# Last six attention groups of a transformer layer kernel put in another order

## The chip, the cores and the metric

The kernel runs on one core of one Trainium2 chip. The metric is the device time of one launch in microseconds (us). The engines are TensorE (PE), VectorE (DVE), ScalarE (ACT), GpSimd (POOL) and SyncE (SP), which only issues DMAs here. Each engine works through its own instructions in the order in which they are written and waits on semaphores.

## The reference

One layer over 4 sequences of 512 tokens, width 256: causal attention with 32 query heads of 8 elements that share 8 key/value heads, then a mixture of experts with 16 experts, 4 per token, and a shared expert; a layer norm behind each.

```python
q, k, v = rope(x @ Wq), rope(x @ Wk), x @ Wv          # k, v repeated 4 times
attn = softmax(where(causal, -inf, q @ k.T) / sqrt(8)); ctx = attn @ v
x = layernorm(x + swapaxes(ctx).reshape(b, t, D) @ Wo)
scores = sigmoid(x @ gate_w.T)                         # 16 experts in 4 groups
idx = top_k(scores * (the 2 best groups by their maximum), 4)
w = scores[idx] / scores[idx].sum()
y = sum over the 4 of w * (silu(x @ W1[e].T) * (x @ W3[e].T)) @ W2[e].T
z = (silu(x @ Ws1.T) * (x @ Ws3.T)) @ Ws2.T
x = layernorm(x + y + z)
```

## The kernel before

The launch has four stages. First the projections and the rotation. Then attention in 32 groups, s = 8 b + g, one for each sequence b and key/value head g; each group has 4 query heads. Then the shared expert over all 2048 tokens (24 units). Then 79 tiles of 128 token rows, gathered by expert, through the routed experts, and the final sum and norm.

**One attention group.** The scores are computed twice. A first pass ("S1 tiles", `s1_tile`, banks S1P) only gives VectorE the row maxima (L1263). It runs five groups ahead and is used up in group 25, so that from group 26 on (`S1_LAST` = 26) there is nothing of it to fill TensorE's time with. The second pass makes the transposed scores S^T, six tiles a group (`s2_tile(s, k)`, k = 0 to 5, into two banks S2P in turn; a tile waits until ScalarE has taken the exponential out of the bank two tiles ago). ScalarE writes exp(S^T) to ATT (`exps`, L684). GpSimd zeroes what is above the diagonal (L577), once for each of the four key tiles kt, and writes V beside a one (L574). `pv(s, kt)` multiplies (L896) and adds up in bank PVP. When all four have run, PVP is copied to PVS (L718 on ScalarE up to group 25, L1338 on VectorE from 26 on), TensorE transposes it into bank MIS (L999), and VectorE divides (L1340, L1341) and counts up `norm_done`. `exps` of the next group for a key tile waits for this group's `pv` of that tile. The S^T tiles 0, 1 and 2 of the next group are issued inside this group (`ahead(0)` to `ahead(2)`).

**Work beside the attention.** When a sequence is done, its output goes through Wo (`oproj`, four pieces, L1023), the residual (`residual`, L1350), the statistics, a rough 1/std on ScalarE (`rough`), a Newton step on GpSimd (`deviation`), the norm (`normalise`, L1376), transposes of pairs of token tiles (`transpose_pair`, L1035, copied out by `copy_pair`), the router's 16 columns of logits (`logits`, L1045), `scores` on ScalarE, `choose` (the top four by 21 small VectorE steps, mask MB), `weigh` (4 steps), `places` (a prefix sum by matmuls with MB, L1054 and L1058) and `place` (4 VectorE steps that write PU, the row each token goes to). `ROUTES` are the portions of this: three sequences of 4 token tiles, then the last sequence in two halves of 2 tiles, HALF (tiles 12, 13) and TAIL (14, 15). GpSimd sends the 64 pieces of rows (4 for each token tile) to their expert's region with indirect DMAs (`send_row`, L551), 16 of them inside groups 21 to 31, the other 48 behind the attention. `beside(s, i)` says what VectorE does behind the i-th maximum of group s while there are S1 tiles; for groups 26 to 31 `group` on VectorE has a list by hand, all of it ahead of the group's PVS copy.

**The shared stretch.** `unit_h(u)` (L1098, bank HP[u % 2]) waits for VectorE's product of unit u - 2 (`units`, L1531); `unit_y` (L1117) gives the output. Between the units lie what is left of the routing, and the tables of the routed stage, which SyncE waits for (`tabs_ready`) before it writes the padding rows. It then waits until all rows are in and fetches the tiles (L433).

**keep_warm** multiplies nothing of use into PVP, ahead of the attention.

## Time and profile before

| | us |
|---|---|
| median of 3 runs | 719.79 |
| lowest, highest | 714.74, 722.31 |
| the profiled execution | 719.98 |
| its span | 718.2 |
| groups 26 to 31 in it | 349.77 to 413.82 |
| end of attention to first tile of the routed stage | 413.82 to 489.77 |

The span is from the first to the last instruction of the execution that was profiled; 1.8 us lie around it. The granted clock of TensorE is given as a share of 2.4 GHz: 1.00 is the upper of its two levels and 0.50 the lower, a value between them is a stretch with both.

### The profile page before, as it was taken

The numbers are of one execution on the slowest core, as the hardware profiler recorded it, in microseconds if no ns is written. First come the engines' busy times: TensorE is split into PE (matmuls) and PEld (weight loads), VectorE is DVE, ScalarE is ACT, GpSimd is POOL, SyncE is SP. The second block draws the span as 40 slices with busy tenths as digits, with TensorE's granted clock in tenths as the row PEclk, the third lists the DMA queues.
The fourth block names the chain that finished last, engine by engine and source line by source line (L and its number), as shares of the span: only waits on it lengthen the run. The fifth ranks groups of instructions, "written<-read, shape, count | busy, mean of one in ns | idle before, by whom it ended". The sixth has DMA issues, their size and how long they took to land.

```text
span 718.2 us, 13381 instructions
## 1 busy us (share of the span) xinstructions
PE 649.7 (90%) x4160; PEld 399.5 (56%) x4160; DVE 450.3 (63%) x1229; ACT 284.8 (40%) x488; POOL 348.1 (48%) x480
## 2 busy tenths in 40 slices
PE   8999899999999998999897788999999999999930
PEld 4586334444445444544243367786777777777720
DVE  3498788877877789686736257524555555555515
ACT  2422546654665455564634422111222222222215
POOL 6495223322432223453533457761666666666654
PEclk9998999999999999999968799999999999999975
DMA  5575608080522600017100012574666666666668
GB/s 202 138 178 135 188 4 216 2 264 3 206 64 96 130 1 4 16 47 164 49 16 9 17 63 105 177 244 102 106 112 113 110 108 109 108 115 110 99 112 284
DMA packets 53092, 77.67 MB, mean 108 GB/s; under 512 B 6235, under 2 KB 47875, under 8 KB 52107
## 3 DMA queue, kind: packets, MB, share of 16 engines
q1 hardware_dynamic: 37747, 56.08, 27.8%
q0 software_dynamic: 14448, 19.31, 16.1%
q10 hardware_dynamic: 832, 1.44, 0.6%
q8 instruction: 37, 0.61, 0.4%
q14 instruction: 28, 0.23, 0.1%
HBM read 42.68 MB, written 33.74 MB: 106 GB/s over the span
## 4 chain that ended last, share of the span: by engine, by line
PE 76%; DVE 16%; DMA 2%; issue 2%; ACT 2%; POOL 1%; SPq 0%; ACTq 0%; DVEq 0%; POOLq 0%
PE S2P L1160 13%; PE PVP L896 10%; PE S1P L866 10%; PE S1P L1173 9%; PE S2P L887 8%; DVE NM L1263 7%; PE S2P L1098 5%; PE S1P L869 3%; PE S1P L1117 2%; PE S2P L1106 2%; PE MIS L999 2%; PE S2P L803 2%; PE MIS L1023 2%; PE PVP L1152 1%; PE MIS L1152 1%
## 5 line engine op out<-in xcount | busy, mean ns | idle before, releaser
L1263 DVE TENSOR_REDUCE NM<-S1P 128x1 f32<-128x384 f32 (+2 forms) x352 | 204.5, 598 | 68.8 <-PE S1P L869 63.5
L684 ACT ACTIVATE ATT<-S2P 128x1024 f32<-128x1024 f32 (+1 forms) x192 | 163.8, 880 | 98.5 <-PE S2P L887 96.2
L596 POOL DMA_INDIRECT acc<-ATT,QS x79 | 122.8, 1554 | 87.7 <-DVE ATT L1617 67.6
L574 POOL COPY VC<-VA 128x8 f32<-128x8 f32 x128 | 24.7, 193 | 223.6 <-ACT ATT L684 223.6
L866 PE MATMUL S1P<-KS,QS 72*128 72x256 bf16 (+1 forms) x472 | 124.6, 307 | 5.5 <-DVE NM L1263 4.7
L1160 PE MATMUL S2P<-W,ATT 128*128 x316 | 106.5, 459 | 0.8 <-DVE ATT L1602 0.8
L887 PE MATMUL S2P<-QS,KS 75*128 75x512 bf16 (+1 forms) x352 | 101.7, 368 | 2.4 <-ACT ATT L684 2.0
L896 PE MATMUL PVP<-ATT,VC 128*32 128x512 f32 (+3 forms) x1024 | 96.8, 454 | 3.5 <-POOL ATT L577 3.4
L866 PEld LDWEIGHTS S1P<-KS,QS 72*128 72x128 bf16 x472 | 43.0, 99 | 93.6 <-DVE NM L1263 74.5
L869 PE MATMUL S1P<-MQ,IDB 128*128 128x128 bf16 (+1 forms) x352 | 85.0, 242 | 0.0
L577 POOL TENSOR_SCALAR_AFFINE_SELECT ATT<-ATT 128x512 f32<-128x512 f32 x128 | 81.3, 635 | 0.0
L1173 PE MATMUL S1P<-QS,ATT 88*128 x316 | 81.2, 379 | 0.0
L757 ACT ACTIVATE ATT<-S2P 128x176 f32<-128x176 f32 x79 | 25.1, 318 | 136.1 <-PE S2P L1160 136.1
L551 POOL DMA_INDIRECT expert_rows<-XT,PU x64 | 64.8, 1012 | 17.0 <-issue 17.0
L1160 PEld LDWEIGHTS S2P<-W,ATT 128*128 128x128 f32 x316 | 59.7, 190 | 22.4 <-issue 1.3
L1173 PEld LDWEIGHTS S1P<-QS,ATT 88*128 88x128 f32 x316 | 53.7, 190 | 4.4
L1098 PE MATMUL S2P<-EARLY,W 128*128 128x256 f32 (+1 forms) x192 | 46.8, 392 | 2.5 <-DVE ATT L1531 2.5
L887 PEld LDWEIGHTS S2P<-QS,KS 75*128 75x128 bf16 x352 | 29.7, 100 | 28.9 <-ACT ATT L684 10.3
L1617 DVE COPY ATT<-S1P 128x256 f32<-128x256 f32 x79 | 33.5, 425 | 18.5 <-DMA acc<-ATT,QS 12.7
L1098 PEld LDWEIGHTS S2P<-EARLY,W 128*128 128x128 f32 (+1 forms) x192 | 35.0, 186 | 11.0 <-DVE ATT L1531 4.7
L1602 DVE COPY ATT<-PVP 128x256 f32<-128x256 f32 x40 | 17.0, 425 | 38.2 <-PE PVP L1152 38.2
L896 PEld LDWEIGHTS PVP<-ATT,VC 128*32 128x32 f32 x1024 | 20.7, 108 | 35.1 <-issue 20.0
(251 smaller groups left out, 811.8 us busy)
## 6 DMA issues: line engine op xcount, KB each, us to landing
QS<-expert_rows SPq DMA_DIRECT2D x79, 136.5 KB, 2.4
QS<-q_parts SPq DMA_DIRECT2D x21, 384.0 KB
W<-in_w SPq DMA_DIRECT2D x2, 3168.0 KB, 12.6
W<-acc SPq DMA_DIRECT2D x16, 256.0 KB, 5.5
q_parts<-W SPq DMA_DIRECT2D x12, 256.0 KB, 6.5
QS<-in_w SPq DMA_DIRECT2D x1, 2816.0 KB
expert_rows<-PADX SPq DMA_DIRECT2D x17, 136.5 KB, 2.2
k_parts<-W SPq DMA_DIRECT2D x24, 96.0 KB, 7.1
```

The source lines that it names most:

```text
L551: nc.gpsimd.indirect_dma_start(xs_d, bass.IndirectOffsetOnAxis(PU[:, t, j:j + 1], 0), X1E[:, t, :], None).then_inc(rows_in, 16)
L577: nc.gpsimd.affine_select(out=PT[kt][:, :, 0:P], in_=PT[kt][:, :, 0:P], compare_op=ALU.is_ge, fill=0.0, base=0, pattern=[[0, GH], [1, P]], ...
L596: nc.gpsimd.indirect_dma_start(acc[n % 2], bass.IndirectOffsetOnAxis(XS[n % BUFS][:, D:D + 1].bitcast(U32), 0), YS[n % 4], None, compute_o ...
L684: nc.scalar.activation(dst, src, ACT.Exp, scale=SCALE).then_inc(exp_done, 1)
L866: nc.tensor.matmul(dst[:, h, :], qs[0:ROWS, slot, h0 + h, q * P:(q + 1) * P], KS[0:ROWS, slot, 0:w], start=(h == 0), stop=True, skip_group ...
L869: nc.tensor.matmul(dst[:, :, w - P:w], IDB[:, :], MQ[:, 0:nh, :], start=False, stop=True, skip_group_check=True).then_inc(s1_ready, 1)
L887: last = nc.tensor.matmul(dst, KS[0:KROWS, slot, kt * P:(kt + 1) * P], qs[0:KROWS, slot, hs, kt * P:T], start=True, stop=True)
L896: last = nc.tensor.matmul(PVP[32 * j:32 * j + 32, kt * P:T], VC[:, kt, :], PT[kt][:, j, :], start=(kt == 0), stop=(kt == QT - 1))
L1098: last = nc.tensor.matmul(HP[u % 2][0:w, j * SB:(j + 1) * SB], w13_sb[:, c, E + j, i * P:i * P + w], x1T[:, c, blk * SB:(blk + 1) * SB], s ...
L1160: last = nc.tensor.matmul(HP[p][:, 0:2 * I], XTS[p][:, c, :], w13_sb[:, c, ds(e, 1), :], start=(c == 0), stop=(c == KC - 1))
L1173: last = nc.tensor.matmul(YP[p][:, 0:D], GTS[p][:, c, :], w2_sb[:, ds(e, 1), c, :], start=(c == 0), stop=(c == 1))
L1263: nc.vector.tensor_reduce(NM[:, q, s % G * GH + h0:s % G * GH + h0 + nh], banks[i % len(banks)][:, 0:nh * w].rearrange("p (h k) -> p h k", ...
```

## The change

In groups 26 to 31 TensorE issues all S^T tiles that it can before it turns to the routing: the order is now tiles 3 and 4, `pv` 0, tile 5, `pv` 1, tiles 0 and 1 of the next group, then the maxima or the routing piece, `pv` 2 and 3, tile 2 of the next group. Each routing step is one group later or more (normalise(2) from 26 to 27, Wo of the first half of the last sequence and the transposes of pairs 4 and 5 in 28, logits(2) in 29, choose(2) in 30, the weights and places(2) in 31). The last sequence's norm is still made in two halves (`NORMS`), but it is routed as one portion of 4 tiles, all of it in the shared stretch. Rows are sent behind the last mask of a group from group 26 on. Before group 26, VectorE's steps in `beside` change places by a few maxima, and two more `keep_warm` of 512 columns stand before the first maxima.

```diff
--- before.py
+++ after.py
...
@@ -547,14 +545,14 @@
                 t, j = divmod(i, TOPK)
-                pool.wait_ge(pu_ready, t // QT + 1 + t // (NT - 2))
+                pool.wait_ge(pu_ready, t // QT + 1)
                 nc.gpsimd.indirect_dma_start(xs_d, bass.IndirectOffsetOnAxis(PU[:, t, j:j + 1], 0),
                                              X1E[:, t, :], None).then_inc(rows_in, 16)
 
             def deviation(r):
 
                 pool.wait_ge(std_ready, r + 1)
-                ts = slice(RT[r].t0, RT[r].t0 + RT[r].n)
+                ts = slice(NORMS[r][0], sum(NORMS[r]))
                 nc.gpsimd.tensor_scalar(SD[:, ts], MV[:, ts, 1], EPS, -0.5, ALU.add, ALU.mult).then_inc(newton, 1)
@@ -577,10 +575,10 @@
                                             pattern=[[0, GH], [1, P]], channel_multiplier=-1).then_inc(sel_done, 1)
-                    if b and g == 2 and kt == 3 or s == NB * G - 3 and kt == 2:
+                    if kt == 3 and (b and g == 2 or s == NB * G - 2):
                         deviation(b - 1 if g == 2 else HALF)
-                    i = rows_sent(s) + kt // 2
-                    if kt % 2 and i < rows_sent(s + 1):
+                    i = rows_sent(s) + (kt // 2 if s < S1_LAST else 0)
+                    if (kt % 2 if s < S1_LAST else kt == 3) and i < rows_sent(s + 1):
                         send_row(i)
...
@@ -696,18 +694,15 @@
                     exps(s, k)
-                    if k == (3 if s < S1_LAST else 4) and s % HG == 2 and s < NB * G - HG:
+                    if k == (3 if s < S1_LAST else 5) and s % HG == 2 and s < NB * G - HG:
                         maxima_rows((s + 2) // HG)
                     if k == 4 and s in PAIR_AT:
                         copy_pair(PAIR_AT[s], MIS)
                     if k == 2 and b and g == 2:
                         rough(b - 1)
-                    if k == 4 and s == NB * G - 4:
+                    if k == 2 and s == NB * G - 2:
                         scores(2, S1P[1])
-                    if k == 2 and s == NB * G - 3:
                         rough(HALF)
-                    if k == 4 and last:
-                        scores(HALF, S1P[0])
                 if not last:
...
@@ -742,12 +737,15 @@
 
-            for u in range(3):
+            unit(0)
+            act.wait_ge(pu_ready, LAST)
+            copy_pair(6, PVP)
+            for u in range(1, 3):
                 unit(u)
-            copy_pair(NT // 2 - 1, PVP)
+            copy_pair(7, TGP[0])
             for u in range(3, 5):
                 unit(u)
-            scores(TAIL, MIS)
+            scores(LAST, MIS)
             for u in range(5, UNITS):
...
@@ -920,32 +918,27 @@
                     s2_tile(s, 4)
+                    pv(s, 0)
+                    s2_tile(s, 5)
+                    pv(s, 1)
+                    ahead(0)
+                    ahead(1)
+                    if max_half is not None:
+                        maxima(max_half, s)
                     if s in PLACES_AT:
                         pe.wait_ge(norm_done, s + 1)
                         places(PLACES_AT[s], MIS)
-                    if s == NB * G - 5:
+                    if s == NB * G - 4:
+                        oproj(LAST, 0, MIS)
+                        oproj(LAST, 1, MIS)
                         transpose_pair(4)
-                    if s == NB * G - 4:
+                        transpose_pair(5)
+                    if s == NB * G - 3:
                         logits(2, S1P[1])
-                    if s == NB * G - 2:
+                    if s == NB * G - 1:
                         places(2, S1P[1])
-                        transpose_pair(6)
-                    if s == NB * G - 1:
-                        logits(HALF, S1P[0])
-                    pv(s, 0)
-                    if s == NB * G - 5:
-                        transpose_pair(5)
-                    if s == NB * G - 4:
-                        oproj(LAST, 0, S1P[0])
-                        oproj(LAST, 1, S1P[0])
-                    s2_tile(s, 5)
-                    ahead(0)
-                    pv(s, 1)
-                    if max_half is not None:
-                        maxima(max_half, s)
                     pv(s, 2)
                     pv(s, 3)
-                    ahead(1)
                     ahead(2)
@@ -989,6 +982,8 @@
                     pe.wait_ge(oproj_used, 2 * b)
+                if s == NB * G - 4:
+                    pe.wait_ge(oproj_used, 2 * NB - 1)
                 if s in LOGITS_AT:
@@ -1028,7 +1023,7 @@
 
-                bank = (MIS, MIS, MIS, MIS, S1P[0], S1P[1], S1P[0], PVP)[i]
+                bank = (MIS, MIS, MIS, MIS, S1P[0], S1P[1], PVP, TGP[0])[i]
                 pe.wait_ge(x1_ready, min(i // 2, LAST) + i // (NT // 2 - 1) + 1)
...
@@ -1067,7 +1062,8 @@
                 keep_warm(WARM[i % S1_TILES])
-            keep_warm(8 * G * HD)
+            for i in range(3):
+                keep_warm(8 * G * HD)
             maxima(0)
@@ -1080,9 +1076,9 @@
                 group(s)
+            for piece in range(2, 4):
+                oproj(LAST, piece, S1P[0])
             pe.wait_ge(pu_ready, LAST)
-            for piece in range(2, 4):
-                oproj(LAST, piece, S1P[1])
 
@@ -1127,13 +1123,13 @@
             unit_h(0)
-            places(HALF, TGP[1])
+            transpose_pair(6)
             units(0, 2)
-            transpose_pair(NT // 2 - 1)
+            transpose_pair(7)
             units(2, 4)
-            logits(TAIL, MIS)
+            logits(LAST, MIS)
             units(4, 7)
-            places(TAIL, MIS, QT * E)
+            places(LAST, MIS, QT * E)
             for t in range(NT):
@@ -1314,24 +1310,24 @@
                         weigh(1, k)
+                if s == NB * G - 5:
                     normalise(2)
-                if s == NB * G - 5:
                     place(1, MIS)
+                if s == NB * G - 4:
+                    residual(LAST, 0, MIS)
                     copy_pair(4)
                     copy_pair(5)
-                if s == NB * G - 4:
-                    residual(LAST, 0, S1P[0])
+                if s == NB * G - 3:
                     for k in range(5):
                         statistics(HALF, k)
-                if s == NB * G - 3:
+                if s == NB * G - 2:
                     for k in range(21):
                         choose(2, k)
+                if s == NB * G - 1:
                     for k in range(4):
                         weigh(2, k)
-                if s == NB * G - 2:
+                    normalise(HALF)
                     place(2, S1P[1])
-                    normalise(HALF)
-                    copy_pair(6)
                 if s >= S1_LAST:
...
@@ -1480,13 +1476,13 @@
                 b, g = divmod(s, G)
-                if b and g == 0 and i in (5, 9):
-                    residual(b - 1, int(i == 9), MIS)
+                if b and g == 0 and i in (3, 8):
+                    residual(b - 1, int(i == 8), MIS)
                 if b and g == 1 and i <= 8:
                     statistics(b - 1, i)
-                if b in (1, 2) and g == 3 and i in (1, 3, 5, 6):
-                    normal_row(b - 1, (1, 3, 5, 6).index(i))
-                if b in (1, 2) and g == 3 and i == 7:
+                if b in (1, 2) and g == 3 and 7 <= i < 11:
+                    normal_row(b - 1, i - 7)
+                if b in (1, 2) and g == 3 and i == 11:
                     normalised()
@@ -1498,8 +1494,8 @@
                     weigh(0, i - 7)
-                if s == 19 and 7 <= i < 11:
-                    place_step(0, i - 7, MIS)
+                if s == 19 and 3 <= i < 7:
+                    place_step(0, i - 3, MIS)
 
@@ -1509,15 +1505,9 @@
                 group(s)
-            for k in range(9):
-                choose(HALF, k)
-            residual(LAST, 1, S1P[1])
+            residual(LAST, 1, S1P[0])
             for k in range(5):
                 statistics(TAIL, k)
-            for k in range(9, 17):
-                choose(HALF, k)
-            for k in range(4):
-                weigh(HALF, k)
             normalise(TAIL)
@@ -1540,21 +1530,19 @@
             dve.wait_ge(pv_done, 4 * NB * G + 4)
-            units(0, 1)
-            place(HALF, TGP[1])
-            units(1, 4)
+            units(0, 4)
             for k in range(10):
-                choose(TAIL, k)
+                choose(LAST, k)
             units(4, 5)
-            for k in range(10, 17):
-                choose(TAIL, k)
+            for k in range(10, 21):
+                choose(LAST, k)
             units(5, 6)
             for k in range(4):
-                weigh(TAIL, k)
-            place(TAIL, MIS, QT * E)
+                weigh(LAST, k)
+            place(LAST, MIS, QT * E)
             units(6, 7)
 
-            dve.wait_ge(pre_ready, len(ROUTES) + 1)
+            dve.wait_ge(pre_ready, NB + 1)
             sq = [P, E, E]
```

What is left out gives the new names to the same slices (`NORMS` for `ROUTES`) and makes four objects of scratch space instead of five.

TensorE's order in group 28 before, from the logits to the transposes of PVS (S2P0, S2P1 the two S^T banks; the rows with 512x2 and 512 are S^T tiles):

```order
L1045 MATMUL S1P1<-GT,EARLY 128x16 x8
L896 MATMUL PVP<-ATT,VC 32x512 x4
L1023 MATMUL S1P0<-WO,CTX 128x256 x4
L887 MATMUL S2P1<-QS,KS 128x512
L887 MATMUL S2P0<-QS,KS 128x512 x2
L896 MATMUL PVP<-ATT,VC 32x384 x4
L896 MATMUL PVP<-ATT,VC 32x256 x4
L896 MATMUL PVP<-ATT,VC 32x128 x4
L887 MATMUL S2P1<-QS,KS 128x512 x2
L887 MATMUL S2P0<-QS,KS 128x384 x2
L999 MATMUL MIS<-IDF,PVS 128x128 x4
```

The same group now, from `pv` 0:

```order
L894 MATMUL PVP<-ATT,VC 32x512 x4
L885 MATMUL S2P1<-QS,KS 128x512
L894 MATMUL PVP<-ATT,VC 32x384 x4
L885 MATMUL S2P0<-QS,KS 128x512 x2
L885 MATMUL S2P1<-QS,KS 128x512 x2
L1018 MATMUL MIS<-WO,CTX 128x256 x4
L1030 MATMUL S1P0<-IDF,XT 128x128 x4
L1030 MATMUL S1P1<-IDF,XT 128x128 x4
L894 MATMUL PVP<-ATT,VC 32x256 x4
L894 MATMUL PVP<-ATT,VC 32x128 x4
L885 MATMUL S2P0<-QS,KS 128x384 x2
L994 MATMUL MIS<-IDF,PVS 128x128 x4
```

The logits have gone to group 29, Wo is written to MIS, the transposes of pairs 4 and 5 have come here from group 27, and the S^T tiles 0 and 1 of group 29 (the rows S2P0 and S2P1 of 128x512 x2) stand ahead of the routing and of the last two `pv`.

VectorE's order in groups 30 and 31 before, from the end of group 29 to the PVS copy of group 31 (XT holds the residual, EARLY the transposed tokens and the routing's scratch):

```order
L1340 RECIPROCAL RC<-MIS 128x16
L1341 TENSOR_TENSOR CTX<-MIS,RC 128x4x32
L1467 TENSOR_TENSOR EARLY<-S1P1,EBASE 128x64
L1470 TENSOR_TENSOR EARLY<-EARLY 128x256
L1472 TENSOR_REDUCE EARLY<-EARLY 128x16
L1474 CAST PU<-EARLY 128x16
L1376 TENSOR_SCALAR XT<-XT,MV,RSTD 128x256 x2
L1392 COPY EARLY<-S1P0 128x2x2x128
L1338 COPY PVS<-PVP 128x512
L1340 RECIPROCAL RC<-MIS 128x16
L1341 TENSOR_TENSOR CTX<-MIS,RC 128x4x32
L1338 COPY PVS<-PVP 128x512
```

VectorE now, from the last steps of choose(2) in group 30 to the end of group 31's routing:

```order
L1432 TENSOR_TENSOR EARLY<-EARLY,IOTA 128x256
L1437 TENSOR_REDUCE MB<-EARLY 128x64
L1334 COPY PVS<-PVP 128x512
L1336 RECIPROCAL RC<-MIS 128x16
L1337 TENSOR_TENSOR CTX<-MIS,RC 128x4x32
L1446 TENSOR_TENSOR EARLY<-EARLY,MB 128x64
L1448 TENSOR_REDUCE EARLY<-EARLY 128x4
L1450 RECIPROCAL EARLY<-EARLY 128x4
L1452 TENSOR_TENSOR XT<-EARLY 128x4x16
L1372 TENSOR_SCALAR XT<-XT,MV,RSTD 128x256 x2
L1463 TENSOR_TENSOR EARLY<-S1P1,EBASE 128x64
L1466 TENSOR_TENSOR EARLY<-EARLY 128x256
```

In group 30 the PVS copy now stands behind choose(2), whose weights follow in group 31; pair 6 is no longer copied out by VectorE.

TensorE's order behind the attention before, from Wo on:

```order
L1023 MATMUL S1P1<-WO,CTX 128x256 x4
L1098 MATMUL S2P0<-EARLY,W13 128x256 x4
L1054 MATMUL S2P1<-MB,UPPER 128x32
L1058 MATMUL S2P1<-MB,ONES 128x32 x12
L1058 MATMUL S2P1<-MB,ONES 128x16
L1098 MATMUL S2P0<-EARLY,W13 128x256 x4
L1098 MATMUL S2P0<-EARLY,W13 96x256 x4
L1035 MATMUL PVP<-IDF,XT 128x128 x4
L1098 MATMUL S2P0<-EARLY,W13 128x256 x8
L1117 MATMUL S1P0<-KS,ATT 128x256 x3
L1045 MATMUL MIS<-GT,EARLY 128x16 x4
```

And now:

```order
L1018 MATMUL S1P0<-WO,CTX 128x256 x4
L1094 MATMUL S2P0<-EARLY,W13 128x256 x4
L1030 MATMUL PVP<-IDF,XT 128x128 x4
L1094 MATMUL S2P0<-EARLY,W13 128x256 x4
L1094 MATMUL S2P0<-EARLY,W13 96x256 x4
L1030 MATMUL S2P1<-IDF,XT 128x128 x4
L1094 MATMUL S2P0<-EARLY,W13 128x256 x8
L1113 MATMUL S1P0<-KS,ATT 128x256 x3
L1040 MATMUL MIS<-GT,EARLY 128x16 x8
L1094 MATMUL S2P0<-EARLY,W13 96x256 x4
L1113 MATMUL S1P1<-KS,ATT 128x256 x3
```

The places of the first half are gone from behind the first unit, a second pair of token tiles is transposed in their stead, and there are 8 matmuls of logits where there were 4.

## Rows read from the trace of the kernel before

**Rows 1.** From the page: TensorE's busy line and the chain of waits by engine.
```profile
PE 649.7 (90%) x4160; PEld 399.5 (56%) x4160; DVE 450.3 (63%) x1229; ACT 284.8 (40%) x488; POOL 348.1 (48%) x480
PE 76%; DVE 16%; DMA 2%; issue 2%; ACT 2%; POOL 1%; SPq 0%; ACTq 0%; DVEq 0%; POOLq 0%
```

**Rows 2.** Groups 26 to 31, shared stretch: length; PE, PEld, DVE, ACT, POOL busy; PEclk; DMA.
```profile
349.77:361.43 11.66, 7.19 (x52) 2.62 (x53) 6.81 (x22) 6.36 (x10) 6.28 (x16) 0.88 0.05 18
361.43:370.28 8.85, 8.66 (x63) 3.74 (x62) 4.26 (x10) 4.43 (x6) 3.43 (x7) 0.77 0.05 18
370.28:383.27 12.99, 12.61 (x72) 7.27 (x72) 3.06 (x9) 5.18 (x8) 4.10 (x9) 0.74 0.04 12
383.27:393.84 10.57, 6.65 (x48) 2.22 (x49) 8.67 (x32) 5.97 (x9) 5.87 (x16) 0.95 0.04 13
393.84:406.36 12.52, 9.47 (x65) 3.88 (x63) 4.62 (x11) 4.54 (x6) 3.70 (x7) 0.63 0.04 12
406.36:413.82 7.46, 5.70 (x49) 2.42 (x49) 1.64 (x6) 3.05 (x5) 4.08 (x9) 1.00 0.07 21
413.82:489.77 75.95, 69.91 (x354) 57.45 (x355) 39.45 (x124) 14.33 (x31) 48.88 (x53) 0.98 0.42 145
```

**Rows 3.** TensorE's waits of 85 to 350 us, total, times, longest.
```profile
PE MIS L1023 <- DVE XT L1350: 2.7, 3, 0.9
PE MIS L999 <- DVE XT L1350: 2.4, 3, 0.8
PE MIS L999 <- DVE PU L1474: 1.6, 1, 1.6
```

**Rows 4.** Timeline of TensorE around its first maxima: start, length, idle before.
```profile
61.07 1.24 PE L874 MATMUL PVP<-VA 128*128 128x128 f32 x4
63.63 0.40 PE L1010 MATMUL MIS<-IDB,NS 128*48 128x128 bf16 x4 [1.32 <-DVE NS L1283]
```

**Rows 5.** Two stretches of 2 us, columns as in rows 2.
```profile
68.00:70.00 2.00, 2.00 (x10) 1.49 (x9) 1.25 (x3) 0.00 (x0) 0.00 (x0) 0.50 0.67 173
420.00:422.00 2.00, 1.79 (x17) 1.55 (x18) 1.55 (x8) 0.20 (x1) 1.63 (x2) 0.53 0.16 63
```

**Rows 6.** Timeline of TensorE, 370 to 414 us.
```profile
375.80 3.65 PE L1023 MATMUL S1P<-WO,CTX 128*128 128x256 f32 x8
392.93 1.11 PE L999 MATMUL MIS<-IDF,PVS 128*128 128x128 f32 x4 [1.59 <-DVE PVS L1338]
407.50 0.96 PE L1045 MATMUL S1P<-GT,EARLY 128*128 128x16 f32 x8
413.97 1.97 PE L1023 MATMUL S1P<-WO,CTX 128*128 128x256 f32 x8 [0.77 <-DVE CTX L1341]
```

**Rows 7.** Timeline of VectorE in group 29: choose, weigh, PVS copy.
```profile
383.62 0.47 DVE L1407 TENSOR_SCALAR EARLY<-EARLY 128x64 f32<-128x64 f32 x1
...
391.32 0.23 DVE L1450 TENSOR_TENSOR EARLY<-EARLY,MB 128x64 f32<-128x64 f32 x1
...
392.19 0.69 DVE L1338 COPY PVS<-PVP 128x512 f32<-128x512 f32 x1
```

**Rows 8.** Timeline of TensorE, shared stretch and start of the routed stage.
```profile
420.21 0.21 PE L1054 MATMUL S2P<-MB,UPPER 128*128 128x32 bf16 x1 [2.55 <-DVE MB L1441]
442.62 1.97 PE L1098 MATMUL S2P<-EARLY,W 128*96 128x256 f32 x8 [1.14 <-DVE ATT L1531]
489.77 0.41 PE L1152 MATMUL PVP<-IDF,QS 128*128 128x128 f32 x2 [0.85 <-DVEq L1595]
```

**Rows 9.** Timelines of GpSimd and of SyncE's queue: first and last row sent; fetches.
```profile
420.07 1.05 POOL L551 DMA_INDIRECT expert_rows<-XT,PU  x1 [0.15 <-issue]
481.31 0.96 POOL L551 DMA_INDIRECT expert_rows<-XT,PU  x1 [0.30 <-issue]
454.88 19.13 SPq L438 DMA_DIRECT2D expert_rows<-PADX  x16
485.50 3.69 SPq L433 DMA_DIRECT2D QS<-expert_rows  x4
```

30 lines of the change are left out of this document (14 added, 16 removed).

## The prediction

> **What bounds the kernel now.** I read the page first: TensorE is busy for 90% of the span, and 76% of the chain that ended last lies on it, 16% on VectorE [rows 1]. So a microsecond counts where TensorE works or waits, and the rest counts where TensorE waits for it. The change touches four places, and I read each in the timeline: the start of the attention, groups up to 25, groups 26 to 31, and the shared stretch. Up to group 25 the S1 tiles fill TensorE; what is lost there are single waits for VectorE [rows 3]. Groups 26 to 31 take 11.66, 8.85, 12.99, 10.57, 12.52 and 7.46 us, 64.05 in all [rows 2]. Two things are to be seen in them: in groups 26 and 29 TensorE is idle for 4 us (7.19 busy of 11.66, 6.65 of 10.57), and in groups 27, 28 and 30 the granted clock is 0.77, 0.74 and 0.63, so that work of the same kind takes longer: 8 matmuls of Wo take 3.65 us there and 1.97 behind the attention [rows 6]. The shared stretch takes 75.95 us, 69.91 of them busy [rows 2]. The routed stage behind it is not touched.
>
> The sums are made against the profiled execution, 719.98 us (span 718.2). The median of the three runs is 719.79, so both give the same forecast. About 1% (7 us) is what a measurement of this kernel can tell from no change, since its runs lie from 714.74 to 722.31.
>
> **Up to group 25.** The residual moves from behind the 6th and 10th maximum of groups 8, 16 and 24 to behind the 4th and 9th. Its matmuls are issued ahead of the 4th S1 tile, so VectorE finds them done. TensorE waited for it 3 times before Wo's second half (2.7 us) and 3 times before the transposes of PVS (2.4 us) [rows 3]. The first wait goes, since the residual is two maxima earlier and takes less than a microsecond; of the second 0.1 us a time stay, since the residual still comes after the maximum of a late tile. That is 4.8 us. Place(0) in group 19 moves four maxima earlier, the norm of the next sequence four later, into gaps of VectorE; of the 1.6 us of wait [rows 3] I take 1.3. Bounds: 0, if VectorE's extra work ahead of the S1 tiles turns into waits for the banks S1P, and 6.7.
>
> Two more warming matmuls of 512 columns stand ahead of the first maxima. One of them with one of 128 columns takes 1.24 us [rows 4], so they are some 0.85 us each, and 1.32 us of the 1.7 fall into a wait that is there already [rows 4]: 0.4 us are added. In return TensorE does not go idle there. Now it does, and soon after it runs at the lower level (0.50 in 68 to 70, the middle one of three alike [rows 5]). In that stretch VectorE is busy 1.25 of 2 us, so at the upper level 6 us could shrink to 3.75. I take -2.25 + 0.4 = -1.9, with -2.3 and +0.4 as bounds.
>
> **Groups 26 to 31.** Group 31 before is the measure, since it ran at 1.00: 7.46 us [rows 2], of which 0.96 are the logits of two tiles [rows 6] and 0.55 of the 0.77 at its end the last norm [rows 6]. A plain group at the upper level thus takes 5.95 us. On it I lay what each group has now:
> - 26: the transposed maxima 0.40 [rows 4], and 0.85, an estimate, for ScalarE's copy of them and for the masks: 7.2. The norm is gone from ahead of the PVS copy, and with it a wait for GpSimd.
> - 27: places(1) 0.65, then VectorE's place(1), about twice the 0.87 of the weights' four steps [rows 7], of which 1.15 sticks out: 7.75.
> - 28: Wo 1.97 [rows 6], the transposes of two pairs (each half of the 1.11 that four such took at 0.50 [rows 6]) 1.1 less overlap, and two copies on VectorE ahead of the PVS copy, hidden but for 0.3: 9.1.
> - 29: logits of four tiles, twice 0.96 less overlap: 7.7.
> - 30: VectorE sets it. It begins choose(2) 0.6 after the group's start, needs 7.70 (383.62 to 391.32 [rows 7]), then 0.69 for the copy [rows 7] and 0.6 for the transposes: 9.6. TensorE is idle for 3 us in it. Only the weights (0.87) are gone from ahead of the copy.
> - 31: places(2), place(2) and the last norm: 8.0. GpSimd's send stands behind the last mask and holds up nothing.
>
> The sum is 49.35. To this comes low clock. Behind the idle of group 29 (1.59 before the transposes alone [rows 6]) came group 30 with 0.63 [rows 2]; so I expect group 31 to run at the lower level, which adds 3.2, and 1.7 for one more fall behind the logits. With 4.9 the six groups take 54.25, and the gain is 9.8. Bounds: 14.7 without any fall, and 3.5 if the clock is as it was.
>
> **The shared stretch.** Let E be the end of the attention, 413.82 before. Then unit 8 began at E + 28.8 (442.62) and the routed stage at E + 75.95 (489.77) [rows 8]. Now: Wo 1.97, unit 0 at 1.75, the transposes of pair 6 at 0.5, unit 1 (a unit is the 1.97 of rows 8 less the overlap with what follows), then a wait for VectorE's first product. That needs the norm of the last two tiles; GpSimd's first row went out at E + 6.25, right behind its part of it [rows 9], and 1.15 more for norm and product give E + 7.4. The wait of 2.55 us before the places of the first half [rows 8] is gone, and 1.4 takes its place. Units 2, 3 and 4, pair 7, one output at 1.3 (three of its matmuls against a unit's four) and the logits of four tiles at 1.9 end at E + 16.3. Unit 5 and an output bring TensorE to E + 19.2. But VectorE now makes ten steps of choose(LAST), 4.4 of the 7.7 us, ahead of the product of unit 4: ready at E + 21.1. The other eleven steps hold unit 5's product to E + 25.2 with TensorE free at 23.0. Then unit, output, places and counts reach E + 29.1, place(LAST) ends at 30.4 and unit 8 begins at E + 30.9: 2.1 later. Three gaps of about 2 us stand there between units of 1.75 us; behind the one gap of 2.55 the clock was 0.53 [rows 5], so I add 2.0 for low clock. The stretch takes 80.0, +4.1.
>
> Is it covered? Behind this, TensorE's order is what it was and has no slack (0.85 us before the first routed tile [rows 8]). The other chain has some: the last row is sent at E + 67.5 and the fetch begins at E + 71.7 [rows 9], which would allow the routed stage from about E + 74. GpSimd's 33rd piece behind the attention needs place(LAST); at 1.30 us a piece (48 of them from 420.07 to 481.31 [rows 9]) that is E + 48, and place(LAST) ends at 30 to 34. SyncE writes the padding for 19.13 us from E + 41.1 [rows 9] and then waits for the rows; 4 us later is still in time.
>
> **Sum.** -4.8 - 1.3 - 1.9 - 9.8 + 4.1 = -13.7, 706.3 us, said as 706.
>
> **Rivals.**
> - *The clock holds.* The S^T tiles ahead keep TensorE fed, and no fall comes: tail -14.7, shared +2.1, early -8.3, so 699. For it: group 31 before at 1.00 with 5.70 of 7.46 busy [rows 2]. Against it: group 30's 3 us of idle. 0.14.
> - *The clock stays low.* In group 28 before, which held logits(2) and Wo, TensorE was busy for 12.61 of 12.99 us and had 0.74 all the same [rows 2]. As the same work is still in groups 27 to 31, the low clock may come with it though the idle is gone. Then the tail gives 3.5, the warming nothing (+0.4), the shared stretch costs 5: -4.8 - 1.3 + 0.4 - 3.5 + 5 = -4.2, 716. 0.19. The Trainium skill, TensorE: Matmul & The Clock Gate, section "A second HAM failure mode: psum-queue depth-cycling", says that short idles between groups of matmuls that cycle through PSUM banks are enough to make the clock swing. By that rule each of the six groups, which all wait for the PVS copy, would fall once, and the time would be this rival's. Groups 27, 28 and 30 agree, group 31 does not.
> - *The order of the S^T tiles is not what sets the groups.* ScalarE, masks and PVS copy then give the same length, and only the waits behind the norm in group 26 and the weights go, with some clock: tail -5.5, 710.5. 0.10. Against it: TensorE is busy or waits for the copy in nearly all of the six groups.
> - *Slower.* The routing of four tiles holds TensorE at the lower level from E to unit 8. Some 20 us of its work lie there; at 0.50 they are 40, of which gaps take up 6: +14 in place of +4.1, and with group 31 low as well and the tail at -3.5 that is 723 or more. It decides once a gap before units 6 to 8 is so long that the work between two gaps never brings the clock back. Against it: the shared stretch as a whole ran at 0.98 [rows 2] with its gaps of 2.55 and 1.14 [rows 8]. 0.06.
>
> The forecast itself (701 to 711) gets 0.51. Faster by over 1% (below 712.6): the forecast, the first rival, the third: 0.75. Within 1%: the second, 0.19. Slower: 0.06. The range holds the first to the third nearly whole, 699 to 716.
>
> **What would show it.** Right: no wait for the residual before Wo's third piece; clock 1.00 from 66 to 72; groups 27 to 29 between 7.5 and 9.5 us; group 30 near 9.6 with 3 us of idle ahead of its transposes, released by the PVS copy; attention over at about 413.8 - 17.8 = 396; unit 8 31 to 33 us behind that; routed stage 79 to 81 us behind that. Wrong: a granted clock below 0.8 in groups 27 to 29, waits for the banks S1P that make up for the residual's, or a fetch of the routed stage that waits for rows or tables.

## The result: 696.83 us, 3% faster and below the range

| | us |
|---|---|
| median of the changed kernel, 4 runs | 696.83 (695.52 to 698.95) |
| median of the kernel before, 4 runs beside them | 718.9 (714.74 to 722.31) |
| ratio | 0.9697, 95% interval 0.9658 to 0.9736 |
| forecast, with its range | 706 (699 to 716) |
| span of the profiled execution, before and now | 718.2 and 695.7 |

Ratios leave out the few executions of a kernel that were over 1.5% slower than its fastest, at a lower mean clock (up to 734.95 us for the kernel before); a range that ends far above its median has one of them in it.

The direction was right, the size was not: the gain is 22 us where 14 were forecast. The page's busy line and chain of the changed kernel:

```profile
PE 642.1 (92%) x4150; PEld 395.3 (57%) x4150; DVE 442.3 (64%) x1207; ACT 284.7 (41%) x488; POOL 348.9 (50%) x480
PE 77%; DVE 13%; DMA 5%; issue 2%; ACT 2%; POOL 1%; SPq 0%; ACTq 0%; DVEq 0%; POOLq 0%
```

TensorE is busy for 7.6 us less than in [rows 1], and VectorE has fallen from 16 to 13% of the chain. The other 14.9 of the 22.5 us of span are idle time of TensorE that is gone. Where both went is seen by stage. The same stretches as in [rows 2], groups 26 to 31 and the shared stretch:

```profile
341.43:348.76 7.33, 6.27 (x52) 2.21 (x52) 5.48 (x18) 5.68 (x10) 5.42 (x14) 1.00 0.02 4
348.76:355.93 7.17, 6.09 (x56) 2.33 (x56) 3.68 (x11) 5.62 (x7) 5.11 (x11) 1.00 0.14 46
355.93:364.78 8.85, 8.37 (x66) 4.48 (x64) 3.03 (x6) 5.07 (x6) 4.03 (x9) 1.00 0.05 16
364.78:373.03 8.25, 7.87 (x65) 4.33 (x63) 2.26 (x7) 5.49 (x9) 4.03 (x9) 0.94 0.06 19
373.03:381.82 8.79, 8.39 (x49) 2.29 (x48) 6.91 (x28) 5.03 (x7) 4.98 (x14) 0.67 0.00 0
381.82:388.71 6.89, 5.00 (x55) 1.84 (x52) 4.70 (x15) 2.46 (x4) 3.89 (x8) 1.00 0.14 44
388.71:466.88 78.17, 72.08 (x353) 59.83 (x353) 36.27 (x102) 14.71 (x32) 49.53 (x53) 0.96 0.41 140
```

| stretch | before | now | difference | forecast |
|---|---|---|---|---|
| start to group 26 | 349.77 | 341.43 | -8.3 | -8.0 |
| groups 26 to 31 | 64.05 | 47.28 | -16.8 | -9.8 |
| end of attention (E) to routed stage | 75.95 | 78.17 | +2.2 | +4.1 |
| routed stage and end | 228.4 | 228.8 | +0.4 | 0 |
| span | 718.2 | 695.7 | -22.5 | -13.7 |

Seven of the 8.8 us that the forecast missed lie in the six groups. TensorE's waits from 80 to 350 us, for the place of [rows 3]: total, times, longest.

```profile
PE S1P L864 <- DVE NM L1259: 4.5, 12, 0.6
PE S2P L885 <- ACT ATT L682: 1.0, 2, 0.8
```

The three rows of [rows 3], 6.7 us together, are gone. The waits for the banks S1P have grown only from 4.2 us, 11 times, to 4.5 us, 12 times, so nothing has come in their place. TensorE at the PVS transposes of groups 27 to 31 and at Wo behind E (timeline: start, length, idle before and what ended it):

```profile
355.44 0.66 PE L994 MATMUL MIS<-IDF,PVS 128*128 128x128 f32 x4 [0.89 <-DVE PVS L1334]
...
364.28 0.66 PE L994 MATMUL MIS<-IDF,PVS 128*128 128x128 f32 x4 [0.48 <-DVE PVS L1334]
...
372.12 1.11 PE L994 MATMUL MIS<-IDF,PVS 128*128 128x128 f32 x4 [0.38 <-DVE PVS L1334]
...
381.32 0.66 PE L994 MATMUL MIS<-IDF,PVS 128*128 128x128 f32 x4 [0.40 <-DVE PVS L1334]
...
387.43 0.66 PE L994 MATMUL MIS<-IDF,PVS 128*128 128x128 f32 x4 [1.27 <-DVE PVS L1334]
388.76 3.47 PE L1018 MATMUL S1P<-WO,CTX 128*128 128x256 f32 x8 [0.67 <-DVE CTX L1337]
```

Up to group 30 every group ends with TensorE idle for less than 0.9 us. Before it was 1.59 in group 29 [rows 6] and 2.79 in group 26, which had 4.47 us of idle in all [rows 2]:

```profile
360.31 1.12 PE L999 MATMUL MIS<-IDF,PVS 128*128 128x128 f32 x4 [2.79 <-DVE PVS L1338]
```

The clock still fell twice in the changed kernel: the transposes at 372.12 took 1.11 us where the others took 0.66, and Wo 3.47 where 1.97 was the length at the upper level [rows 6]. The first fall shows in group 30 (0.67), which still was no longer than 8.79 us. VectorE says why (timeline of group 30; first and last step of choose(2), then the copy):

```profile
373.77 0.18 DVE L1403 TENSOR_SCALAR EARLY<-EARLY 128x64 f32<-128x64 f32 x1
...
379.62 0.59 DVE L1437 TENSOR_REDUCE MB<-EARLY 128x64 bf16<-128x256 f32 x1
380.58 0.69 DVE L1334 COPY PVS<-PVP 128x512 f32<-128x512 f32 x1 [0.37 <-PE PVP L894]
```

choose(2) runs from 373.77 to 380.21, 6.44 us. TensorE at the lower level is through with `pv` 0.37 us later. The two take the same time side by side, so the fall is nearly hidden.

The shared stretch, for [rows 8] (timeline of TensorE, the rows with a wait):

```profile
397.75 1.97 PE L1094 MATMUL S2P<-EARLY,W 128*96 128x256 f32 x8 [1.41 <-DVE ATT L1521]
...
410.06 1.99 PE L1094 MATMUL S2P<-EARLY,W 128*128 128x256 f32 x8 [0.38 <-DVE ATT L1521]
414.02 1.99 PE L1094 MATMUL S2P<-EARLY,W 128*128 128x256 f32 x8 [1.97 <-DVE ATT L1521]
...
419.59 3.52 PE L1094 MATMUL S2P<-EARLY,W 128*96 128x256 f32 x8 [1.43 <-DVE ATT L1521]
...
466.88 0.41 PE L1148 MATMUL PVP<-IDF,QS 128*128 128x128 f32 x2 [0.86 <-DVEq L1583]
```

These are the starts of units 2, 6, 7 and 8 and of the routed stage. Unit 8 begins at 419.59, E + 30.9. The 1.97 us ahead of unit 7 is VectorE's second portion of choose(LAST) in front of a product. For [rows 9], the first row sent behind E and the first fetch (timelines of GpSimd and of SyncE's queue, one fence each):

```profile
396.37 1.04 POOL L549 DMA_INDIRECT expert_rows<-XT,PU  x1 [0.16 <-issue]
```

```profile
463.27 3.69 SPq L431 DMA_DIRECT2D QS<-expert_rows  x4
```

The rows start at E + 7.7 and the fetch at E + 74.6, where it began at E + 71.7 before [rows 9]. TensorE is still not the one that waits for it: its 0.86 us before the first routed tile are what they were (0.85 [rows 8]).

### The profile page after: what moved, and what is told of

Its sections match the earlier page's. It is cut to its first block, busy times and chain, and to the rows that moved or that the text cites. A ratio compares the mean times of both kernels' runs of the same rounds, so it can differ in the third digit from the quotient of the medians.

```text
span 695.7 us, 13336 instructions
## 1 busy us (share of the span) xinstructions
PE 642.1 (92%) x4150; PEld 395.3 (57%) x4150; DVE 442.3 (64%) x1207; ACT 284.7 (41%) x488; POOL 348.9 (50%) x480
## 4 chain that ended last, share of the span: by engine, by line
PE 77%; DVE 13%; DMA 5%; issue 2%; ACT 2%; POOL 1%; SPq 0%; ACTq 0%; DVEq 0%; POOLq 0%
PE S2P L1156 12%; PE PVP L894 11%; PE S1P L864 10%; PE S1P L1169 9%; PE S2P L885 9%; DVE NM L1259 7%; PE S2P L1094 5%; PE S1P L867 3%; PE S1P L1113 3%; DMA acc<-ATT,QS 3%; PE MIS L994 2%; PE S2P L1102 2%; PE MIS L1018 2%; DMA XT<-in_xT 1%; PE PVP L1148 1%
## 5 line engine op out<-in xcount | busy, mean ns | idle before, releaser
L549 POOL DMA_INDIRECT expert_rows<-XT,PU x64 | 65.1, 1016 | 17.0 <-issue 16.7
L1605 DVE COPY ATT<-S1P 128x256 f32<-128x256 f32 x79 | 33.5, 424 | 16.8 <-DMA acc<-ATT,QS 11.6
L1590 DVE COPY ATT<-MIS 128x256 f32<-128x256 f32 x39 | 16.5, 424 | 37.3 <-PE MIS L1148 35.9
```

Of the source, the lines that this page charges most:

```text
L549: nc.gpsimd.indirect_dma_start(xs_d, bass.IndirectOffsetOnAxis(PU[:, t, j:j + 1], 0), X1E[:, t, :], None).then_inc(rows_in, 16)
```

## Experiments

Each kernel ran beside the kernel before on the same chip, and ratios are to that one. "Tail" is the time from the transposes of PVS at the end of group 25 to E: 64.96 us before (348.86 to 413.82), 48.20 now (340.51 to 388.71). In the windows quoted below, a group reaches from one such transposition to the next; the columns are those of [rows 2].

### One warming matmul again

The changed kernel with a single `keep_warm`, as before.

```diff
-            for i in range(3):
-                keep_warm(8 * G * HD)
+            keep_warm(8 * G * HD)
             maxima(0)
```

> The changed kernel with one warming matmul of 512 columns ahead of the first maxima, as before, in place of three. If the two added ones keep the clock up, as the prediction had it, then TensorE waits some 1.3 us there again, the granted clock falls to 0.50 for some 6 us soon after, and group 0's first S^T tiles come 1.9 us (prediction) to 2.7 us (by the two traces, 4.06 us less the 1.35 that the start of the S1 tiles differs) later: 698.7 to 699.5 us against 696.8. Rival: the difference of the two traces there is one of the start alone, and the matmuls only cost their time: 696.4 us, clock 1.00 or low in both.

Measured: 696.56 us (695.54 to 716.76), ratio 0.9684 (0.9609 to 0.9759). TensorE at the first maxima (timeline), and the windows of 60 to 72 us there:

```profile
62.27 0.40 PE L1005 MATMUL MIS<-IDB,NS 128*48 128x128 bf16 x4 [1.33 <-DVE NS L1278]
```

```profile
60.00:72.00 12.00, 9.71 (x64) 5.75 (x64) 9.48 (x19) 3.64 (x6) 2.60 (x5) 1.00 0.57 129
```

The idle of 1.33 us is back and the clock stays at 1.00. Two pairs of traces without a fall in the first 100 us give the price: the transposes of PVS ahead of group 26 come at 339.02 here and at 339.03 in a variant below with all three, and at 345.49 with one and 345.48 with three where VectorE's steps are at their old places. So the two matmuls cost nothing and bring nothing there. The idle is not enough to explain the fall at 68 to 70 us [rows 5]. Nor is the code: of the five profiled kernels whose start is that of the kernel before, two had 1.00 through the first 100 us. Whether the warming makes such falls rarer is not shown: they stand in three of six traces with one such matmul (one from 42 to 54 us, ahead of this place) and in two of eight with three, the changed kernel's own among them (0.50 at 86 to 88 us).

### The steps up to group 25 at their old places

Not in the lines below: the norm's steps in group 3 of sequences 1 and 2 also go back, from behind the 8th maximum to behind the 2nd.

```diff
-                if b and g == 0 and i in (3, 8):
-                    residual(b - 1, int(i == 8), MIS)
+                if b and g == 0 and i in (5, 9):
+                    residual(b - 1, int(i == 9), MIS)
...
-                if s == 19 and 3 <= i < 7:
-                    place_step(0, i - 3, MIS)
+                if s == 19 and 7 <= i < 11:
+                    place_step(0, i - 7, MIS)
```

> The changed kernel with VectorE's residual, norm and place steps behind the maxima where they were before (residual behind the 6th and 10th, norm from the 2nd, place from the 8th). The prediction: TensorE waits 5.1 us for the residuals and 1.6 us for place(0) again, and the time is 6.1 us up, 702.9. Rival: part of it was given back in other waits (the two traces differ by 4.3 us from the first S^T tiles to group 26), so 701.1, with fewer waits for the banks S1P and for ScalarE in its place. Second rival: nothing, 696.8, if VectorE's extra work was the bound all along.

Measured: 705.83 us (704.05 to 706.58), ratio 0.9816 (0.9758 to 0.9875). TensorE's waits from 85 to 350 us:

```profile
PE MIS L1018 <- DVE XT L1346: 2.7, 3, 0.9
PE MIS L994 <- DVE XT L1346: 2.4, 3, 0.8
PE MIS L994 <- DVE PU L1470: 1.6, 1, 1.6
```

All three waits are back, to the tenth. The transposes ahead of group 26 come at 345.48. In the six variants of the changed kernel below and above that leave this part alone and had 1.00 through the first 100 us, they come at 338.23 to 339.62, four of them within 339.02 to 339.05. So the steps are worth 6.4 us. The tail is 3.1 us longer in this trace, and that is a fall in group 31, which took 9.03 us at 0.64 here and 6.11 at 1.00 in the trace of the changed kernel. Between the medians lie 9.0 us; what of that is the steps and what is falls is only seen in the traces.

### The S^T tiles: order undone, and order alone

First the changed kernel with TensorE's order inside the groups as before; every step stays one group later.

```diff
                     s2_tile(s, 4)
-                    pv(s, 0)
-                    s2_tile(s, 5)
-                    pv(s, 1)
-                    ahead(0)
-                    ahead(1)
...
+                    pv(s, 0)
+                    s2_tile(s, 5)
+                    ahead(0)
+                    pv(s, 1)
                     pv(s, 2)
                     pv(s, 3)
+                    ahead(1)
                     ahead(2)
```

> The changed kernel with TensorE's order inside groups 26 to 31 as before: the routing ahead of pv 0, S^T tile 0 of the next group ahead of pv 1, tile 1 behind pv 3. Which group a step is in stays as changed. Groups 26 to 31 took 64.05 us before and 47.3 changed. Theory feed (the S^T tiles ahead are what shortened them): 57 to 60 us, time 707 to 710, low clock in several groups. Theory steps (the routing steps one group later, each with its inputs ready, are what shortened them): 48 to 51 us, time 697 to 701, clock as in the changed kernel.

Measured: 697.76 us (694.41 to 699.35), ratio 0.9699 (0.9629 to 0.9768): that of the changed kernel. The tail takes 49.9 us, 1.7 more, and that is again a fall in group 31 (8.13 us at 0.69). Group 27 is even shorter by 1.1 us in the old order (6.17 for 7.25), group 30 longer (10.29).

Then the other way round, the kernel before with the new S^T order alone and every routing step in its old group. (Not in the lines below: the transposes of pair 5 and Wo stand with the group's other routing pieces, and ScalarE's copy of the maxima and the scores of sequence 2 one exponential later.)

```diff
                     s2_tile(s, 4)
+                    pv(s, 0)
+                    s2_tile(s, 5)
+                    pv(s, 1)
+                    ahead(0)
+                    ahead(1)
...
-                    s2_tile(s, 5)
-                    ahead(0)
-                    pv(s, 1)
                     pv(s, 2)
                     pv(s, 3)
-                    ahead(1)
                     ahead(2)
```

> The kernel before with only TensorE's order inside groups 26 to 31 changed: tile 5, pv 1, tiles 0 and 1 of the next group, then the maxima or the routing, pv 2 and 3. The routing steps stay in their old groups (ScalarE's copy of the maxima and the scores of sequence 2 stand one exponential later, since they would block it otherwise). Theory feed: groups 26 to 31 take 50 to 54 us in place of 64.05, time 705 to 709 against 718.9. Theory steps: 60 us or more, time 714 or more, the wait behind the norm in group 26 (2.79 us) and low clock still there.

Measured: 717.51 us, ratio 0.998 (0.9944 to 1.0016), no gain. The tail takes 64.03 us. Groups 26 to 31 in its trace:

```profile
346.18:356.76 10.58, 7.03 (x56) 2.25 (x54) 7.43 (x24) 7.24 (x11) 6.22 (x16) 0.98 0.06 19
356.76:367.71 10.95, 9.79 (x63) 3.83 (x63) 3.58 (x9) 5.19 (x6) 4.18 (x9) 0.70 0.04 14
367.71:378.68 10.97, 9.28 (x71) 5.34 (x72) 3.05 (x8) 5.66 (x9) 4.04 (x9) 1.00 0.05 14
378.68:388.64 9.96, 7.45 (x47) 1.98 (x47) 8.28 (x32) 5.07 (x6) 5.20 (x14) 0.83 0.04 14
388.64:398.49 9.85, 7.17 (x64) 2.95 (x64) 4.25 (x10) 4.26 (x6) 4.11 (x9) 0.94 0.05 15
398.49:408.47 9.98, 8.13 (x49) 3.09 (x49) 1.24 (x3) 3.33 (x5) 3.32 (x7) 0.67 0.05 16
```

The falls have moved (27, 29 and 31 now, where it was 27, 28 and 30 [rows 2]) and the sum has stayed. Both directions agree: the reordering of the S^T tiles is not what gave the time. What is left of the change in these groups is the routing steps, those that are a group later and those of the last sequence that have gone from groups 30 and 31; no run takes these two apart.

### choose(2) one group later still

The changed kernel with the 21 steps behind the PVS copy of group 30, so that group 30 holds nothing of the routing.

```diff
-                if s == NB * G - 2:
+                if s == NB * G - 1:
                     for k in range(21):
                         choose(2, k)
-                if s == NB * G - 1:
                     for k in range(4):
```

> The changed kernel with choose(2) behind the PVS copy of group 30, at the start of VectorE's list for group 31. Between the transposes of groups 29 and 30 lie 9.20 us in the changed kernel at a clock of 0.63, 8.62 in the run with one warming matmul at 0.80. Theory 1 (choose ahead of the copy sets group 30, as the prediction had it): group 30 shrinks to 6 to 7 us, group 31 grows from 6.1 to 11 to 12. Theory 2 (TensorE at its lower level sets it, choose is only just hidden): group 30 stays at 8.5 to 9.2 us whenever its clock is below 0.8 and group 31 grows all the same. Either way the sum of both grows by 3 us or more: about 700 us.

Measured: 700.29 us (698.24 to 702.39), ratio 0.9759 (0.9698 to 0.9819). Groups 30 and 31:

```profile
369.84:375.98 6.14, 5.76 (x47) 2.03 (x48) 1.24 (x3) 5.28 (x10) 3.54 (x12) 1.00 0.00 0
375.98:387.93 11.95, 5.77 (x54) 2.44 (x54) 9.95 (x38) 2.97 (x4) 4.95 (x10) 0.78 0.08 25
```

A plain group takes 6.14 us; the forecast had 5.95. In group 31 the places now wait for MB, 4.29 us in one piece, and the clock comes down to 0.78. In the trace of the changed kernel the two took 9.20 and 6.11. So choose(2) costs 3.1 us in group 30 and 5.8 in group 31: in 30 only the copy waits for it, in 31 the places do as well, and in this trace the clock falls behind that wait.

### The shared stretch with another split

The changed kernel with the logits of the last four tiles one unit earlier and choose(LAST) in three portions of seven steps.

```diff
-            units(2, 4)
+            units(2, 3)
             logits(LAST, MIS)
-            units(4, 7)
+            units(3, 7)
...
-            for k in range(10):
+            for k in range(7):
                 choose(LAST, k)
             units(4, 5)
-            for k in range(10, 21):
+            for k in range(7, 14):
                 choose(LAST, k)
             units(5, 6)
+            for k in range(14, 21):
+                choose(LAST, k)
```

> The changed kernel with the logits of the last four tiles ahead of unit 4 instead of unit 5, and choose(LAST) in three pieces of 7 steps in place of 10 and 11. TensorE waits 0.38, 1.97 and 1.43 us for the products of units 4, 5 and 6 now. Theory 1 (TensorE's order ends the shared stretch): 2.5 to 3.5 us of these waits go and the routed stage starts 2.5 us earlier behind the attention, 694.3 us. Theory 2 (the rows end it: the fetch is issued 74.6 us behind the attention, TensorE starts at 78.2): the waits go, but the start comes only 0.5 to 1.3 us earlier, 695.8, and TensorE then waits for the fetched rows.

Measured: 694.57 us (694.28 to 697.37), ratio 0.9682 (0.9627 to 0.9737); its interval takes in that of the changed kernel, but from E to the routed stage it takes 73.78 us where it was 78.17. The waits of TensorE in the stretch (timeline):

```profile
397.36 1.97 PE L1093 MATMUL S2P<-EARLY,W 128*96 128x256 f32 x8 [1.62 <-DVE ATT L1520]
...
416.36 1.97 PE L1093 MATMUL S2P<-EARLY,W 128*96 128x256 f32 x8 [1.43 <-DVE ATT L1520]
421.60 1.99 PE L1093 MATMUL S2P<-EARLY,W 128*128 128x256 f32 x8 [0.25 <-DVE ATT L1520]
```

The 0.38 and the 1.97, together 2.35 us, are gone. How much of the 4.4 us is the split shows beside traces whose code behind E is that of the changed kernel and where Wo takes 1.99 us as it does here, not 3.47. In three of them (the second experiment, the old S^T order and the changed kernel kept warm) the stretch takes 76.61 to 76.74 us. (A fourth, with one warming matmul at the start, has 78.34, with a fall in unit 7.) So the split is worth 2.9 us, and Wo at the lower level 1.5; it takes 3.56 us in the trace with choose(2) later still, and the stretch 78.17 again. From the trace with the old S^T order (E at 388.93), units 6 and 8:

```profile
408.82 1.99 PE L1094 MATMUL S2P<-EARLY,W 128*128 128x256 f32 x8 [0.39 <-DVE ATT L1521]
...
418.33 3.41 PE L1094 MATMUL S2P<-EARLY,W 128*96 128x256 f32 x8 [1.43 <-DVE ATT L1521]
```

Unit 8 begins at E + 29.4 there and at E + 26.6 with the split. With the split the fetch begins at E + 71.1, so the rows did not hold the routed stage at E + 76.6.

### The norm of the third sequence, alone

The kernel before with normalise(2) moved from group 26 to 27.

```diff
                         weigh(1, k)
-                    normalise(2)
                 if s == NB * G - 5:
+                    normalise(2)
```

> The kernel before with one line moved: normalise(2) in group 27 ahead of place(1) instead of in group 26. The PVS copy of group 26 waited for it and TensorE 2.79 us for the copy. Theory waits (each wait for a step whose input comes late costs its own length): 64.0 us of groups 26 to 31 become 61 to 62, time 718.9 less 2.5. Theory clock (the waits cost mostly by the low clock that follows them): group 27 also goes from 0.71 to 1.00 and the groups take 57 to 59 us, time 712 to 714.

Measured: 716.59 us, ratio 1.0016 (0.9968 to 1.0065). The wait of 2.79 us before the transposes of group 26 is gone and the tail of this trace is 58.89 us, 6.1 less, but the times show no gain. In this trace a fall in the first 60 us (mean 0.91) puts the transposes ahead of group 26 at 350.50, 1.6 us later than in the trace of before; in the other runs it cannot be read. Of the 6.1 us, 2.8 are group 26 (8.61 for 11.45) and 2.7 lie in groups 27 and 28, where the clock was higher (1.00 and 0.85 for 0.71 and 0.74). What the step is worth stays open.

### The kernel before, its waits filled

Warming matmuls into a free bank S1P where TensorE waits anyway: three of 512 columns before the transposes of group 26, two before those of group 29, and three (not in the diff) before pair 6 in group 30. The trace shows each as two instructions. No wait is taken away, no step moved.

```diff
+                if s in (NB * G - 6, NB * G - 3):
+                    for i in range(2 if s == NB * G - 3 else 3):
+                        warm_in(S1P[0], 8 * G * HD)
                 pe.wait_ge(pvs_ready, s + 1)
```

> The kernel before with warming matmuls of 512 columns into bank S1P0 where TensorE waits: three ahead of the transposes of PVS in group 26, two in group 29, three ahead of the transposes of pair 6 in group 30. The waits stay, only the clock can change. Theory clock (low clock was most of what the change took away): granted clock near 1.00 in groups 27, 28 and 30 (0.71, 0.74, 0.60 before), groups 26 to 31 in 56 to 58 us instead of 64, time 711 to 713. Theory waits: clock up or not, no more than 2 us are gained, 717 or more.

Measured: 710.24 us (708.05 to 721.23), ratio 0.9878 (0.9805 to 0.995). Groups 26 to 31:

```profile
345.49:356.93 11.44, 9.53 (x62) 3.36 (x61) 7.43 (x24) 7.26 (x11) 6.26 (x16) 1.00 0.06 18
356.93:363.70 6.77, 6.77 (x64) 3.13 (x64) 4.46 (x9) 3.48 (x5) 3.41 (x7) 1.00 0.07 23
363.70:373.44 9.74, 9.35 (x73) 5.36 (x72) 3.05 (x8) 5.18 (x8) 4.10 (x9) 1.00 0.05 16
373.44:383.94 10.50, 7.99 (x53) 2.53 (x52) 8.82 (x32) 6.81 (x10) 5.87 (x16) 1.00 0.04 13
383.94:393.70 9.76, 9.15 (x71) 3.92 (x70) 4.89 (x10) 3.48 (x5) 3.47 (x7) 1.00 0.05 17
393.70:400.73 7.03, 5.71 (x51) 2.43 (x50) 1.24 (x3) 3.89 (x6) 4.08 (x9) 1.00 0.06 20
```

This is the run that splits the 16.8 us. The clock is 1.00 in all six groups, and the tail 56.51 us, 8.5 less. Groups 26, 29 and 31 are as long as before to 0.01 us (11.45, 10.50 and 7.02 before, 11.44, 10.50 and 7.03 with the filling); 27, 28 and 30 give all of it (9.13, 12.99 and 12.59 before). The medians agree: the ratio is worth 8.8 us. Half of what the change took out of the tail was low clock. The other half, 56.51 down to 48.20, is seen by group: 26 from 11.44 to 7.68, 27 from 6.77 to 7.25, 28 from 9.74 to 8.84, 29 from 10.50 to 7.84, 30 from 9.76 to 9.20, 31 from 7.03 to 6.11. The two groups that ended with TensorE waiting for VectorE, 26 and 29, give 6.4 of the 8.3, at 1.00 in both traces.

### Both at once

The kernel before with the norm one group later, and the waits of groups 29 and 30 filled.

```diff
-                    normalise(2)
                 if s == NB * G - 5:
+                    normalise(2)
...
+                if s == NB * G - 3:
+                    for i in range(2):
+                        warm_in(S1P[0], 8 * G * HD)
```

> The kernel before with both edits that shortened its tail alone: the norm of the third sequence one group later, and warming matmuls in the waits of groups 29 and 30. If low clock and waits are two separate parts of what the change removed, they add up: the tail from the first transposes of PVS of group 26 to the end of the attention takes 56.5 - 2.8 = 53.7 us, at a granted clock of 1.00 throughout, and the time is about 707.5. If the low clock is tied to the work itself (logits and Wo in group 28), group 28 falls again (10.5 us or more) and the tail is 56 or more: 710 or above.

Measured: 711.41 us (708.24 to 713.29), ratio 0.9901 (0.9872 to 0.9931), tail 56.57 us. The parts do not add up in this trace. Its group 28:

```profile
364.13:375.45 11.32, 10.94 (x72) 5.98 (x71) 3.05 (x8) 5.18 (x8) 4.10 (x9) 0.85 0.04 14
```

Group 26 takes 8.61 us and 27 8.07, both at 1.00, 16.7 where the filled kernel needs 18.2. But group 28, which is busy for 10.94 of 11.32 us, falls to 0.85 and gives 1.6 of it back. The trace with the norm moved alone, in which these groups have the same code, shows the same: 11.32 us at 0.85. So in both traces in which nothing but the norm was moved in groups 26 to 28 the clock fell in group 28, with no idle over 0.95 us in 26 and 27; in the one in which the wait was filled it did not. The expectation's second branch is met in its numbers, though not in its reason, since the same work in group 28 ran at 1.00 in the run before this one.

### The changed kernel kept warm

One warming matmul of 256 columns before each PVS transposition of groups 29 to 31 and one ahead of Wo.

```diff
+                if s >= NB * G - 3:
+                    warm_in(S1P[0], 4 * G * HD)
                 pe.wait_ge(pvs_ready, s + 1)
...
+            warm_in(S1P[0], 4 * G * HD)
             for piece in range(2, 4):
```

> The changed kernel with one warming matmul of 256 columns while TensorE waits for the PVS copy of groups 29 to 31, and one ahead of Wo's last pieces. Theory 1, the idle before the copy is what is followed by the lower level: the granted clock is 1.00 in groups 29 to 31 and behind E (Wo 1.97 us in place of 3.47). Group 30 keeps its length, since choose(2) sets it at either level (9.2 us); so 1.5 to 3 us are gained, all behind E or, where the fall would have landed in group 31, there: about 694.5. Theory 2, the fall has nothing to do with these waits: the clock falls once in groups 30 or 31 as before and the time is that of the changed kernel, 696.8.

Measured: 696.93 us (695.5 to 698.07), ratio 0.9702 (0.967 to 0.9735): nothing. Wo behind E takes 1.99 us and group 30 has 1.00. The fall is in group 31 instead, 7.57 us at 0.77. Group 30 takes 9.42 us, with TensorE waiting 3.22 of them for the copy behind choose(2), though it has the upper level.

### Everything together, and group 30 filled

First the split of the shared stretch, the warming matmuls and, from group 28 on, two rows sent in a group in place of one.

```diff
-    return 2 * min(5, max(0, s - 21)) + max(0, s - 26)
+    return 2 * min(5, max(0, s - 21)) + max(0, s - 26) + max(0, s - 28)
```

> The changed kernel with the warming matmuls of the kernel before this one, the logits of the last four tiles ahead of unit 4 with choose(LAST) in three parts of seven steps, and two rows sent in each group from 28 on in place of one. If the gains add up, 2.2 us (the split, as it was measured alone) and 1.5 to 3 us (clock): 692, with the routed stage starting 73 to 74 us behind E and the tail at 48 us. If the clock falls all the same: 694.5, the time of the split alone. The two rows a group bring the fetch of the routed stage forward by 3 to 5 us, which no wait of TensorE shows as needed: nothing by themselves; if GpSimd's sends delay masks, group 29 or 30 is longer by up to 1 us.

Measured: 693.42 us (692.26 to 694.75), ratio 0.9653 (0.9629 to 0.9677). The routed stage begins at E + 73.71, group 31 falls again (7.63 us at 0.78), the additional rows show in no wait of TensorE.

Then the same with two more warming matmuls of 512 columns in the wait of group 30 (four instructions in the trace, the "four more" of the expectation).

```diff
+                if s == NB * G - 2:
+                    for i in range(2):
+                        warm_in(S1P[0], 8 * G * HD)
                 if s >= NB * G - 3:
                     warm_in(S1P[0], 4 * G * HD)
```

> The version with all gains so far, and TensorE's wait for the PVS copy of group 30 filled nearly whole: four more warming matmuls of 512 columns, 1.85 us in front of a wait that was 1.95. Theory 1, a fall follows a long wait ahead of it: with no wait over 0.9 us from group 26 on, the granted clock is 1.00 in group 31 too, which takes 6.2 us in place of 7.6, and the tail 47.9 us in place of 49.3: about 692. Theory 2, the fall in group 31 comes from its own work or from the long run at the upper level before it: 0.78 again, group 31 at 7.6 us, 693.4.

Measured: 692.85 us (690.78 to 694.01), ratio 0.9623 (0.9592 to 0.9653), whose upper end lies below the lower end of the changed kernel's interval, 0.9658. It is the fastest version that was run, 4 us below the changed kernel. Groups 30 and 31:

```profile
372.15:381.13 8.98, 8.19 (x55) 3.03 (x54) 7.50 (x28) 6.04 (x10) 6.25 (x15) 1.00 0.08 30
381.13:387.97 6.84, 5.69 (x56) 2.20 (x56) 4.39 (x13) 2.32 (x3) 4.48 (x8) 1.00 0.08 25
```

Filled nearly whole, group 30 is followed by 1.00 in group 31, as theory 1 had it. Group 31 takes 6.84 us, not 6.2: TensorE waits 0.96 us in it for masks, and in front of them GpSimd has sent a row (1.01 us at 383.95). The tail is 48.71 us for 49.26. Against the version without the filling, the intervals of the ratios overlap, so 0.6 us is not shown.

## Why the prediction was wrong

**Up to group 25: right in its two waits.** -4.8 and -1.3 were forecast for the residual and for place(0), and undoing them (with the norm's steps) cost 6.4 us in the traces. All three rows of [rows 3] went, where the forecast had left some of the second.

**The warming: wrong.** The -1.9 were worth nothing. The reason given, TensorE idle and soon after it the lower level [rows 4, 5], was a succession in one execution; the same idle was followed by 1.00 in another. That the sum of the early part came out, -8.0 against -8.3, is luck: the steps gave 6.4, a fall in the trace of before cost 3.4 (its transposes at 348.86 for 345.49), and a fall at 84 to 90 us in that of the changed kernel took 1.5 back (340.51 for 339.03).

**Groups 26 to 31: the step that failed, 7.0 us too long.** Two terms share it. First, the low clock: 4.9 us, of which 3.2 in group 31 "at the lower level". The fall came in group 30, where VectorE's 6.44 us of choose(2) cover it, and all that it cost was some 0.45 us at the transposes of group 29 (1.11 for 0.66). In other kernels with the same steps in each group it did land in group 31 (9.03, 8.13, 8.44, 7.57 and 7.63 us, for 6.11 at 1.00), so 1.5 to 3 us is what a single execution may show, but not 4.9. Second, the sizes: 49.35 us of plain work, and 47.28 were measured with that fall in them. Group by group it was 7.2, 7.75, 9.1, 7.7, 9.6 and 8.0 against 7.33, 7.17, 8.85, 8.25, 8.79 and 6.89. Place(1) in 27 and place(2) in 31 were priced too high, by 0.6 and up to 1.1 us, and choose(2) at its 7.70 us from [rows 7] (7.60 without the gap behind it), where it took 6.44. What was right is that group 30 is set by VectorE at the upper level, where TensorE then waits 3.2 to 3.7 us for the copy in four traces, that the plain group has 6 us, and that the waits for the norm and for choose in groups 26 and 29 go. The order of the S^T tiles, to which the first rival gave the merit of a steady clock, has no part in it: the third rival said so, but its price for the rest (-5.5 us) was much too low.

**Low clock before was half of what the tail gained.** The forecast had read 0.77, 0.74 and 0.63 in [rows 2], priced the groups at the upper level, and then put 4.9 us of low clock back. Filling the waits of the kernel before, and nothing else, brought 8.5 us in the tail, so in that trace all of that low clock goes when the waits are filled. The rival "the clock holds" came nearest (699), and was given 0.14 because of an idle of 3 us in group 30. The idle was there in five variants (3.22 to 3.69 us in four, 1.95 in one), and in all five the clock was low in group 31, for 1.5 to 3 us; in the three traces of the new steps with 0.40 to 1.28 us there group 31 ran at 1.00. So the objection was sound and only its weight was wrong.

**The rival of the low clock did not come.** Groups 27 to 29 ran at 1.00, 1.00 and 0.94, with the logits and Wo in them. The Trainium skill, TensorE: Matmul & The Clock Gate, section "A second HAM failure mode: psum-queue depth-cycling", tells of a kernel in which short idles between groups of matmuls that cycle through PSUM banks were frequent enough for the clock to swing. Here groups 26 to 28 have such idles, of 0.80 us (for an exponential, at 347.85), 0.89 and 0.48, and no fall behind them, and the three groups ran at 1.00 in all nine traces of kernels with these steps; one came in group 30 behind 0.38, and in the kernel with filled waits none. As a rule that makes each group fall it is refuted for this kernel; as a cause of single falls it stays open.

**The shared stretch: unit 8 came out by luck, the rest too dear.** Unit 8 was forecast at E + 30.9 without low clock and began there, but at the lower level: Wo lost 1.5 us behind E, the residual waits for Wo, and choose(LAST) began as much later. In three traces with the same code and Wo at 1.99 us unit 8 begins at E + 29.4. Two errors cancel. VectorE's part was too dear: the first ten steps of choose(LAST) were priced at 4.4 us from group 29 before [rows 7], where masks stand beside them, and took 2.8 (406.89 to 409.67), so the product for unit 6 is ready at E + 19.9 where 21.1 was forecast, and at E + 21.3 only because of Wo. TensorE's wait ahead of unit 6 is 0.38 in either case, where 1.9 were forecast. And the 2.0 us of low clock, put between the gaps, were 1.5 right behind E. Unit 8 itself took 3.52 us, but this costs nothing: from unit 8 to the routed stage it is 47.3 us, where it was 47.15 before [rows 8]. So +2.2 was measured for +4.1. The fetch was not late, as forecast.

**What is open.** What makes the clock fall is not settled. Filling waits held it at 1.00 in groups 26 to 31 of the two kernels in which all the long ones were filled. But removing a wait did not always hold it, falls also came behind no idle over 0.95 us, and at the start of the attention the same code has fallen in one execution and not in another. Each kernel has a single trace.

## What to carry over

Behind a stretch where an engine waits and its clock then falls, price both: the wait, and the slow work after it, as two terms with a trace of their own; a few warming matmuls in the wait measure the second in one run. Where a step of VectorE covers the group it stands in, a fall of the clock beside it is free, and the same fall one group later costs 1.5 to 3 us, so the low-clock term needs a place before it gets a size. Take the price of small VectorE steps from a stretch with the same work of GpSimd beside them. A fall that stands in one trace is an event of that execution until a second trace of the same code shows it too.

## What the runs showed of the hardware

**Small VectorE steps beside GpSimd's mask.** The same 21 steps of choose took 7.60 us in group 29 before (383.62 to 391.22) and 6.44 in group 30 now. All of the difference sits in four steps. Three coincide with a mask (`affine_select`, 0.63 us) before: L1407 at 383.62 took 0.47 us for 0.18 now, L1415 at 385.23 0.71 for 0.54, and L1426 at 387.24 0.71 for 0.23; GpSimd's masks began at 383.41, 385.23 and 387.23. The fourth, L1424 at 386.75, took 0.45 for 0.23 beside the end of a row's send and a small copy of GpSimd. Now only L1411 at 375.09 took 0.54, beside the mask of 374.92; in the shared stretch, with sends beside it and no mask, the same step took 0.22. Not every step suffers: a reduction at 376.18 beside the mask of 375.99 took its 0.22. Two of the slowed steps (L1415, L1426) read two tensors in SBUF, the other two and the reduction read one. The Trainium skill, GPSIMD Engine Reference, section "1. Specifications", says that GpSimd shares its SBUF interface with VectorE, and that it contends with VectorE's steps that have two SBUF inputs or a 2-port mode; the first two steps agree, and for the other two the rows don't tell the mode. No run was made to separate this from other causes.

**A row's send beside a long VectorE step.** Before, the sends took 0.96 us at the median, but the one at 449.75 took 2.01, beside a VectorE step of 1280 elements with two inputs (1.48 us, at 449.44). The send at 445.68, beside another such step (1.49 us, at 445.86), took 0.96, so the cause is not shown.

**The fall that has no place.** In the first 100 us, where five profiled kernels have the same TensorE code as the kernel before up to group 25, the mean clock of 60 to 100 us was 0.91 in two of them and 1.00 in three, and one of these three had 0.91 in the first 60 us. The transposes ahead of group 26 come at 345.49 and 346.18 where the mean is 1.00 in both stretches, and at 347.45, 348.86 and 350.50 where one of them has 0.91. So single executions of the same code up to there differ by 1 to 5 us of the 718, as much as many edits.
